# Two weight casts in the front of a Mamba and experts kernel: the first expert's from DVE to ScalarE, the second expert's three decays later

**Profiler page.** How to read it: one execution, slowest core, us unless ns; L and a number is a source line. 1 busy time by engine, 2 the same in 40 slices (tenths; PEclk the granted TensorE clock), 3 DMA queues, 4 the chain that set the end, 5 groups by cost and what they waited for, 6 DMA issues and landing times.

```text
span 159.3 us, 2711 instructions; the slowest of 8 cores (156.5 to 159.3 us)
## 1 busy us (share of the span) xinstructions
PE 138.0 (87%) x895; PEld 116.3 (73%) x895; DVE 120.3 (76%) x202; ACT 91.6 (58%) x173; POOL 106.5 (67%) x89
## 2 busy tenths in 40 slices
PE   7993489999869999778989768999979999999970
PEld 5662368565427889568978757998959999999970
DVE  2596799999899889999599999642566566676742
ACT  4479599887959399761312115338337665556510
POOL 1559499999999999999979996629903330005001
PEclk9999758999999999996999999999999999999998
DMA  3997296796389896000000000000000000000011
GB/s 91 160 209 258 39 253 139 94 269 171 114 167 292 132 242 233 19 0 0 4 0 2 0 0 4 0 0 0 6 0 0 0 4 0 0 0 4 2 33 33
DMA packets 11405, 11.84 MB, mean 74 GB/s; under 512 B 1208, under 2 KB 7544, under 8 KB 11392
## 3 DMA queue, kind: packets, MB, share of 16 engines
q1 hardware_dynamic: 11088, 11.57, 29.9%
q10 hardware_dynamic: 304, 0.11, 0.4%
HBM read 11.35 MB, written 0.33 MB: 73 GB/s over the span
## 4 chain that ended last, share of the span: by engine, by line
POOL 25%; PE 25%; issue 19%; DMA 14%; DVE 11%; SPq 3%; ACT 1%; POOLq 1%; DVEq 0%; ACTq 0%
POOL state L1189 11%; DMA b_rep<-bc_dram 6%; DMA w_stage<-wu 6%; POOL w_lo L1215 5%; POOL wd_lo L1222 4%; POOL state L1197 3%; PE ps_g L522 3%; PE ps_g L518 3%; PE ps_g L519 2%; PE ps_u L522 2%; PE ps_u L518 2%; PE ps_m L550 2%; PE ps_u L519 2%; DVE state L974 2%; DVE state L966 2%
## 5 line engine op out<-in xcount | busy, mean ns | idle before, releaser
L1189 POOL TENSOR_TENSOR state<-u,b_rep 128x512 f32<-128x512 f32 x31 | 41.5, 1364 | 2.6 <-ACT b_rep L732 2.5
L785 ACT ACTIVATE sg<-ps_g 128x512 f32<-128x512 f32 x32 | 19.1, 597 | 38.5 <-PE ps_g L522 38.5
L1054 DVE TENSOR_TENSOR hm<-sg,ps_u 128x512 f32<-128x512 f32 x32 | 21.8, 683 | 19.7 <-PE ps_u L522 12.7
L1222 POOL TENSOR_TENSOR wd_lo<-w_down,wd_hi 128x512 fp32r<-128x512 f32 x8 | 10.9, 1382 | 23.9 <-ACT wd_hi L779 23.9
L518 PE MATMUL ps_g<-x_hi,w_lo 128*128 128x256 f32 x64 | 19.8, 309 | 4.4 <-DVE hm L1054 3.8
L1215 POOL TENSOR_TENSOR w_lo<-w_stage,w_hi 128x1024 fp32r<-128x1024 f32 x8 | 18.9, 2368 | 5.0 <-ACT w_hi L773 5.0
L1197 POOL TENSOR_TENSOR state<-state 128x512 f32<-128x512 f32 x13 | 21.2, 1629 | 1.5 <-DVE state L974 0.9
L522 PE MATMUL ps_g<-x_lo,w_hi 128*128 128x256 f32 x64 | 18.2, 285 | 0.6 <-DVE x_lo L1043 0.5
L522 PE MATMUL ps_u<-x_lo,w_hi 128*128 128x256 f32 x64 | 18.0, 282 | 0.0
L519 PE MATMUL ps_u<-x_hi,w_hi 128*128 128x256 f32 x64 | 18.0, 282 | 0.0
L518 PE MATMUL ps_u<-x_hi,w_lo 128*128 128x256 f32 x64 | 18.0, 282 | 0.0
(11 more groups left out here) (179 smaller groups left out, 350.9 us busy)
## 6 DMA issues: line engine op xcount, KB each, us to landing
b_rep<-bc_dram SPq DMA_DIRECT2D x12, 256.0 KB, 5.4
w_stage<-wg SPq DMA_DIRECT2D x8, 256.0 KB, 4.0
w_stage<-wu SPq DMA_DIRECT2D x8, 256.0 KB, 4.6
w_down<-wd SPq DMA_DIRECT2D x8, 256.0 KB, 5.7
state<-conv_rows SPq DMA_DIRECT2D x1, 512.0 KB, 7.6
w_sb<-w SPq DMA_DIRECT2D x2, 256.0 KB, 6.6
xf<-x SPq DMA_DIRECT2D x2, 128.0 KB, 3.4
win_sb<-win SPq DMA_DIRECT2D x2, 128.0 KB, 3.4
```

The costliest lines, as they stand in the source:

```text
L785: fn(sg[:, p % 2, :], ps_g[p % 2][:, :], ACT.Silu).then_inc(silu_ready, 1)
L1054: tt(hm[:, p % 2, :], sg[:, p % 2, :], ps_u[p % 2][:, :], ALU.mult).then_inc(hm_ready, 1)
L1189: tt(both(state[:, n, :]), both(u[:, c, :]), twice(b_rep[:, q % B_RING, tile(n % 2)]), ALU.mult).then_inc(w_ready, 1)
L1222: tt(wd_lo[:, e, :], w_down[:, e, :], wd_hi[:, e, :].bitcast(F32), ALU.subtract).then_inc(wd_lo_made, 1)
```

**Timings so far.**

- median of 3 runs: 161.93 us (161.02 to 171.7)
- the profiled execution's own time: 161.07 us
- span of its slowest core: 159.3 us
- spans of the cores: 156.5 to 159.3 us
- mean granted clock of the cores: 0.960 to 0.988
- busy: TensorE, DVE, ScalarE, GpSimd: 138.0, 120.3, 91.6, 106.5 us

**Task.**

```python
xz = layernorm(x) @ in_proj_w.T
xi, z = split(xz)
xc = silu(conv1d(xi, 4 taps) + conv_b)
dt, B, C = split(xc @ x_proj_w.T)
dt = softplus(dt @ dt_proj_w.T + dt_proj_b)
dA = exp(dt[..., None] * A);  dBx = dt[..., None] * B * xc[..., None]
h_t = dA_t * h_(t-1) + dBx_t;  y_t = sum_n h_t * C_t        # scan over 256 positions
x = x + ((y + D * xc) * silu(z)) @ out_proj_w.T
x = x + relu(layernorm(x) @ ffn_w1.T + b1) @ ffn_w2.T + b2  # then residual and layernorm
for e in range(8):                                          # every position, every expert
    acc += (silu(x @ Wg[e]) * (x @ Wu[e])) @ Wd[e]
out = layernorm(x + acc)
```

**Change tried.** The cast of expert 0's high part leaves DVE and goes to ScalarE, behind the third decay of the first sequence, where the cast of expert 1 was. That of expert 1 moves behind the sixth decay. The cast of expert 2 stays. The operation is an `activation` with Copy on ScalarE where it was a `tensor_copy` on DVE; size and types are the same, 128x1024 float32 to float32r.

```diff
@@ ScalarE: for n in range(NS): exps(0, n) ...
                 if n == 2:
                     diag(1)
-                if n == 2:
-                    split_hi(1)
+                if n in (2, 5):
+                    split_hi(n // 3)
                 if n == 13:
                     split_hi(2)
@@ DVE: helpers
-            def split_hi(e):
-                dve.wait_ge(stage_loaded[e % STAGE_RING], 2 * DMA * (e // STAGE_RING + 1))
-                nc.vector.tensor_copy(w_hi[:, e, :, :], w_stage[:, e % STAGE_RING, :, :]).then_inc(w_hi_made[e], 1)
-
@@ DVE: program
             for t in range(NT):
                 conv(t)
             norm1_end(1)
-            split_hi(0)
             for i in range(DA0_RING - 1):
                 zero_ps(i)
             split_bc()
```

**After the run.** New time over old: 0.9939, so faster.

| | before | after |
|---|---|---|
| median of all runs | 161.19 us (lowest 160.35) | 160.14 us (lowest 159.83) |
| ratio, 95% interval | 1 | 0.9939 (0.9915 to 0.9962) |
| span of the slowest core | 159.3 us | 158.3 us |
| spans of the other cores | 156.5 to 158.8 us | 156.7 to 158.3 us |
| DVE, ScalarE busy | 120.3, 91.6 us | 119.0, 92.5 us |

The changed kernel is about 1.0 us faster (161.19 - 160.14 = 1.05 us; by the ratio 0.0061 * 161.2 = 0.98 us).

The account below looks back on a forecast made before the run. The prediction took the front's chain through DVE (weights' wait, cast, projection copy) as the bound; freeing the copy saves about 1.2 us: 161.9 - 1.2 = 160.7 us, or 159.9 from the profiled 161.07. It took 160.4 us, range 158.9 to 161.9 us.

Parts of the forecast that it names:

- The chain: Front, DVE: 1.32 us idle for expert weights, 1.19 us cast, then projection copy at 14.45 us, on which everything later hangs.
- two different starting points: End time: 161.9 us less 1.2 gives 160.7 us; the profiled run's 161.07 us would give 159.9 us.
- the sum: Front, DVE: the projection copy can start at about 13.3 us, gaining 14.45 - 13.28 = about 1.2 us, nearly all kept.
- u would just fail to bound the front: GpSimd's product u ends at 15.58 us, DVE's first product would start at 15.67 us, so u takes none of the gain.
- ScalarE's slack: ScalarE: one more 1.05 us cast ahead of decays 6 and 7 fits; the 1.31 us wait behind the tenth shows slack.
- The way to the other side: Late decays reach DVE later, or TensorE stays longer at its lower clock in expert pairs: 162.5 us; slower by over 2%: 0.04.

Follow-up runs that it names:

- the changed kernel run again: The changed kernel, nothing altered, on the same chip as the kernel before with the small cast reading PSUM: 160.08 us, ratio 0.995 (0.9932 to 0.9969).

**Why the prediction was right.**

**The chain was read rightly.** It was said that DVE's wait for the first expert's weights and the cast behind it hold up the copy of the projection, and that everything later hangs on it. On the core that sets the end the first product started at 16.84 us before and at 15.80 us after, GpSimd's first stretch 1.04 us earlier, its low parts 1.07 and 1.06 us earlier, and the span ended 1.0 us earlier. The time went from 161.19 to 160.14 us, where 160.4 us was forecast. The forecast took 1.2 us off two different starting points, 161.93 us (a median of three runs) and 161.07 us, and chose a number between the results; from the 161.19 us measured now the same step gives 160.0 us.

**The main cause, sharper than it was forecast.** The prediction counted the cast as work taken out of a chain. What the change took out is a race with a transfer: the weights landed late on four of eight cores, and DVE, which runs in program order, stood still for them 0.90 to 1.49 us, then cast for 0.69 to 1.19 us, and then did what TensorE waited for. Most of the standing still was free, since the projection was not ready either: the weights landed at most 0.26 us behind the moment at which the copy could have started. It was the cast beginning that late that moved the copy by 0.50 to 1.30 us. On the four cores where the weights were there, the cast took 0.68 us inside DVE's wait for the projection and the first product started at 15.18 to 15.81 us, as in the changed kernel. A cast of the same size put back into that place, of data that had landed long before, left the kernel as fast as the changed one (ratio to before 0.9945, 0.9902 to 0.9988, against 0.9939). So the 1.19 us of work were not the cost by themselves; the late start was, and the time of the kernel is that of a core that is late. Of the 1.19 us only 0.68 us are the cast's own time: it had begun while GpSimd was still at an earlier product.

**The collision that the sum did not see.** The sum took the start of the copy, 14.45 us less 13.28 us, as the gain. On the late cores more was lost behind the copy, as the small cast of B and C took 0.82 to 0.98 us against 0.29 us, while GpSimd made its product u. When that cast alone was made to read its source from PSUM, it took 0.42 us on all cores, and the kernel before went from 160.80 to 160.29 us, ratio 0.9971 (0.9952 to 0.9991). The sum said further that u would just fail to bound the front. It does bound it, by about 0.05 us (DVE waits 0.71 us for u, and waited 0.66 us for the spread of B before).

**Why the number still came close.** On the core that the prediction read, the first product came 3.62 us behind the projection, and after the change it comes 1.94 to 2.00 us behind it on every core. So the change is worth 1.6 to 1.7 us there, not 1.2: 1.19 us in the copy and 0.53 us in the small cast, less 0.05 us for u. But the slowest core after is another one, whose projection itself ended 0.63 us later (13.85 against 13.22 us), and this leaves 1.0 us. That the sum of 1.2 us lay so near the measured 1.0 us is luck: it left out a gain of 0.5 us, and it did not ask which core would be the slowest afterwards.

**Why the small cast takes so long.** On the Trainium skill's page "SBUF — State Buffer", section "SBUF: two separate sides", GpSimd and DVE share one pair of SBUF ports as an exclusive lock; a DVE instruction takes it in a 2-port mode, which a float32 copy from SBUF to SBUF triggers, and whichever of the two starts first holds it for its whole instruction. The traces agree: the small cast from SBUF ended 0.14 to 0.15 us behind the end of u (15.72 against 15.58 us, and 15.69 against 15.54 us), and from PSUM it ran through beside it. In the changed kernel the small cast begins only 0.06 us ahead of u on most cores (14.35 against 14.41 us), so little more delay of the copy than that puts it behind.

**ScalarE's slack.** It was said that the wait of 1.31 us behind the tenth decay leaves room for one more cast of 1.05 us. It does: the wait is 0.59 us after the change, and from the first product to the end of the span the changed kernel takes no longer (141.3 to 141.6 us, against 141.3 to 141.7 us before, where the granted clock is 1.00). Near 40 us DVE does wait for a decay on all eight cores, 0.51 to 1.02 us, and before on five of them, 0.17 to 1.02 us; that wait costs no time that these spans show. The room is small. With two casts more, DVE waited 1.15 to 1.86 us near 31 us, through ScalarE's silu of the second sequence and TensorE's order, a path that the prediction did not name.

**The place.** With the cast kept on DVE but moved behind the second state's product, the kernel took 160.54 to 160.82 us (ratio 0.9974, 0.9951 to 0.9997). The front is as free as with the cast on ScalarE, but one of GpSimd's products took 1.76 us beside the moved cast, against 1.27 us, and GpSimd, which has no gap in this stretch, carried these 0.5 us on. DVE's own delay had vanished in a wait near 40 us. With the cast on ScalarE no product of GpSimd took longer there.

**The way to the other side.** The prediction feared a longer stretch at TensorE's lower clock. Both profiles' slowest cores have one, and it is the same: the mean granted clock from 60 to 84 us is 0.93 of 2.4 GHz on core 6 before and on core 4 after. It is found on two cores before and on three after, the others show 1.00. On core 6 before, TensorE had been idle 1.92 us ahead of 72.45 us, and from 72.9 to 75 us the granted clock was 0.50, which is 1.2 GHz, with matmuls 0.21 us apart against 0.12 us before the pause. On core 4 after, the same stretch begins at 71.42 us. It costs a core about 1.0 us: its span ends 142.3 to 142.5 us behind the first product, without it 141.3 to 141.7 us. After the change the three cores that have it are the slowest, with 157.7 to 158.3 us against at most 157.0 us.

**What stays open.** With DVE only waiting for the weights and casting nothing, the ratio was 0.998 (0.9958 to 1.0003), but in the profiled execution no core was late, so the share of the bare wait is not settled. Its direct part is small, at most 0.26 us by the landings in the kernel before. An estimate from the same traces: such a delay of the copy is more than the 0.06 us by which the small cast is ahead of u, and would add the 0.5 to 0.9 us by which that cast is longer when it comes behind; no run shows this alone.

**What to carry to other kernels.**

An instruction at the head of an in-order engine that waits for a large transfer should be read on all cores, not on the slowest alone: if some cores show it without a wait, the cost is the race, and a place behind the landing will do, on an engine that has slack there and disturbs no engine that has none. Before moving work, look at what runs directly behind it, for a shift of some tenths of a microsecond can push a DVE copy or cast that reads and writes only SBUF into a GpSimd product, and here that cost the rest of the product. It goes the other way too: a DVE cast put beside a busy GpSimd costs GpSimd time. Reading the operand from the PSUM bank in which it still lies avoided the collision here, for about 0.1 us where there was none.

**What the hardware showed beyond that.**

- The 128x1024 cast on DVE takes 0.68 us alone, and up to 1.23 us beside GpSimd's products; ScalarE takes 1.04 to 1.05 us in all cases seen.
- A 96x256 cast on DVE takes 0.29 us from SBUF alone, 0.82 to 1.21 us when it starts inside GpSimd's product u, and 0.42 us from PSUM, met or not. Met by the end of an earlier GpSimd product it took 0.33 to 0.82 us (0.58 us on core 3 of the changed kernel run again, with no harm to the first product).
- Where the expert's cast on DVE met u, GpSimd suffered too: u took 1.71 us on two of the late cores. It takes 1.26 us where no DVE cast from SBUF runs as it starts, and 1.35 us on the cores that are not late, where the small cast began 0.06 us before it. The moved cast did the same to a product later on, 1.76 us against 1.27 us.
